# Gate products moved ahead of transposes, and one ScalarE function set for logarithm and exponential

**Profiler page.** One profiled execution on the slowest core, in us unless ns is written; L12 is line 12 of the kernel. 1 busy time (PEld: TensorE's weight loads), 2 busy tenths in 40 slices (PEclk: granted clock), 3 DMA queues, 4 the chain that ended last, 5 costly groups with the idle time before them and its releaser, 6 DMA issues.

```text
span 185.4 us, 4278 instructions
## 1 busy us (share of the span) xinstructions
PE 161.4 (87%) x1555; PEld 120.2 (65%) x1555; DVE 140.0 (76%) x355; ACT 99.1 (53%) x243; POOL 91.0 (49%) x132
## 2 busy tenths in 40 slices
PE   6689799985999988869999967799799978699993
PEld 2356466662867656538678845689699857476681
DVE  5588899996899999999999887967825811364643
ACT  8743964378465554615576469778758742500000
POOL 5455538683146894798797981752314340000000
PEclk9999999999999999969999999999999999999999
DMA  4899870000010000000000900000000000003324
GB/s 128 254 304 327 173 136 8 5 8 2 23 31 16 12 2 9 0 5 4 0 4 0 222 8 0 4 0 0 0 4 0 2 0 4 0 4 113 113 70 156
DMA packets 14100, 9.95 MB, mean 54 GB/s; under 512 B 5480, under 2 KB 14064, under 8 KB 14080
## 3 DMA queue, kind: packets, MB, share of 16 engines
q1 hardware_dynamic: 14048, 9.68, 19.7%
q10 hardware_dynamic: 32, 0.01, 0.0%
HBM read 7.39 MB, written 2.10 MB: 51 GB/s over the span
## 4 chain that ended last, share of the span: by engine, by line
PE 44%; DVE 27%; issue 9%; POOL 6%; ACT 5%; SPq 3%; DMA 2%; ACTq 0%; POOLq 0%; DVEq 0%
PE PS L1091 8%; PE PS L997 6%; PE PS L1079 4%; PE PS L951 4%; POOL SM L473 3%; PE PS L862 3%; DVE NRM L1313 2%; PE PS L826 2%; PE PS L925 2%; PE PS L908 2%; PE PS L1062 2%; DMA X<-in_x 2%; DVE W L1283 2%; DVE VM L1123 2%; DVE SS L1354 2%
## 5 line engine op out<-in xcount | busy, mean ns | idle before, releaser
L473 POOL TENSOR_TENSOR SM<-SM,neghalf 128x16 f32<-128x16 f32 x8 | 23.5, 2937 | 9.4 <-DVE SM L1305 9.4
L951 PE MATMUL PS<-MU,QKT 128*128 128x256 f32 x64 | 15.3, 381 | 0.7 <-ACT QKT L634 0.6
L590 ACT ACTIVATE D<-PS 128x512 f32<-128x512 f32 x16 | 9.4, 596 | 11.6 <-PE PS L828 10.5
L862 PE MATMUL PS<-QKT 32*128 32x128 f32 x256 | 12.1, 305 | 3.8 <-DVE W L1283 2.0
L826 PE MATMUL PS<-late,identb 128*128 128x512 bf16 x30 | 11.7, 389 | 3.5 <-ACT W L590 2.1
L1091 PE MATMUL PS<-QKT,VE 128*128 128x256 f32 x64 | 14.6, 384 | 0.0
L513 POOL TENSOR_SCALAR QKT<-QKT,DR 128x256 f32<-128x256 f32 x16 | 7.5, 478 | 14.2 <-DVE DR L1363 14.1
L862 PEld LDWEIGHTS PS<-QKT 32*128 32x128 f32 x256 | 9.0, 193 | 8.4 <-DVE W L1283 2.9
L590 ACT ACTIVATE W<-PS 128x512 f32<-128x512 f32 x16 | 9.6, 599 | 8.9 <-PE PS L828 8.5
L1091 PEld LDWEIGHTS PS<-QKT,VE 128*128 128x128 f32 x64 | 11.9, 190 | 2.7 <-DVE QKT L1449 1.2
L951 PEld LDWEIGHTS PS<-MU,QKT 128*128 128x128 f32 x64 | 11.8, 190 | 2.6 <-issue 1.1
(11 more groups left out here) (186 smaller groups left out, 444.4 us busy)
## 6 DMA issues: line engine op xcount, KB each, us to landing
X<-in_x SPq DMA_DIRECT2D x8, 256.0 KB, 4.0
C<-in_ctx SPq DMA_DIRECT2D x16, 128.0 KB, 3.6
W<-in_L_ffn_w SPq DMA_DIRECT2D x4, 512.0 KB, 7.0
out<-QKT SPq DMA_DIRECT2D x7, 256.0 KB, 2.1
MROW<-MHL SPq DMA_DIRECT2D x24, 4.0 KB
MU<-in_L_ffn_mu SPq DMA_DIRECT2D x1, 256.0 KB, 5.9
B2R<-in_L_ffn_b SPq DMA_DIRECT2D x16, 16.0 KB, 1.7
out<-QKT SPq DMA_DIRECT2D x2, 128.0 KB, 1.8
```

The lines of the kernel that those rows point to most:

```text
L473: pool.tensor_tensor(SM[:, u, 4], SM[:, u, 3], neghalf[:], ALU.pow).then_inc(gn_rs, 1)
L590: act.activation(DEC[b % 2][:, c, half:H:2, :], PS[:, arg_bank(v, half), :].rearrange("p (h i) -> p h i", h=HPC), ACT.Exp).then_inc(dec_sb, 1)
L862: mm = pe.matmul(PS[:, r, hh * P:(hh + 1) * P], QKT[rows, v, DC + hh, :], QKT[rows, v, hh, :], start=True, stop=True)
L951: mm = pe.matmul(PS[:, 1, c * ES:(c + 1) * ES], XNT[:, b % 2, k, c * P:(c + 1) * P], MU[:, k], start=(k == 0), stop=(k == DC - 1))
```

**Timings so far.**

| what | value |
|---|---|
| times of three runs | 186.61, 189.72, 190.48 us; median 189.72 us |
| profiled execution | 187.12 us, span 185.4 us |
| PE busy | 161.4 us (87%) |
| DVE busy | 140.0 us (76%) |
| ACT busy | 99.1 us (53%) |
| POOL busy | 91.0 us (49%) |
| chain that ended last | PE 44%, DVE 27%, issue 9%, POOL 6%, ACT 5% |

**Computes.**

```python
def xattn(q, k, v, Wi_w, Wi_b, Wf_w, Wf_b, gn_w, gn_b):     # q = layernorm(x), k = v = ctx
    gate_in = jnp.concatenate([q, k, v], axis=-1)
    itilde = jnp.einsum('bsd,hd->bhs', gate_in, Wi_w) + Wi_b[None, :, None]
    ftilde = jnp.einsum('bsd,hd->bhs', gate_in, Wf_w) + Wf_b[None, :, None]
    csum = jnp.cumsum(jax.nn.log_sigmoid(ftilde), axis=-1)
    Fmat = csum[..., :, None] - csum[..., None, :]
    Dtilde = jnp.where(mask, Fmat, -jnp.inf) + itilde[..., None, :]
    max_d = jnp.max(Dtilde, axis=-1, keepdims=True)
    D = jnp.exp(Dtilde - max_d)
    Ctilde = jnp.einsum('bhid,bhjd->bhij', qh, kh) * D / TAU
    maxit = jnp.maximum(jnp.abs(jnp.sum(Ctilde, axis=-1, keepdims=True)), jnp.exp(-max_d))
    Htilde = jnp.einsum('bhij,bhjd->bhid', Ctilde, vh) / (maxit + 1e-06)
    ...   # each head normalised, times gn_w, plus gn_b
def ffn(x, ...):
    xn = layernorm(x) * ln_gamma + ln_beta
    logits = einsum(l2norm(xn) * scale, l2norm(mu))          # 256 slots
    dispatch, combine = softmax(logits, tokens), softmax(logits, slots)
    h = gelu(einsum(dispatch^T xn, w1) + b1)                 # exact gelu
    return combine @ (h @ w2 + b2)
x = x + xattn(layernorm(x), ctx, ctx, ...)
x = x + ffn(layernorm(x), ...)
```

**Patch.** ScalarE loads, ahead of its first copy, a table set that holds both logarithm and exponential. On TensorE `gates(0)` and `gates(1)` move ahead of later transposes, `gate_biases` with them, `gates(3)` ahead of `qk_transposes(8)`, and one warming product and one wait (on an event that `gates(0)` now waits for) go. On VectorE `norm(7)` moves behind the gate rows of group 0.

```diff
@@ -546,6 +546,7 @@
                 if g == 1:
                     act.wait_ge(row_step, 8)
                 act.copy(GA, PS[2 * GH:4 * GH, GTB[g], 0:SEQ]).then_inc(ga_sb, 1)
+            act.preload_act_table_set("natural_log_exp_and_others")
             act.wait_ge(consts, 3)
             act.copy(REP[:], ident[:, 0:GH].unsqueeze(2).to_broadcast([P, GH, HD])).then_inc(rep_sb, 1)
             act.copy(SEL[:], ident[0:2 * H, 0:2 * H].rearrange("p (g h) -> p g h", g=2).unsqueeze(2)
@@ -729,7 +730,6 @@
                 pe.wait_ge(q_sb, t + 1)
                 pe.wait_ge(c_in[b], 16 * NC)
                 if t == 3:
-                    pe.wait_ge(wt_step, 1)
                     pe.wait_ge(b1_sb, 1)
                 if t >= 4:
                     pe.wait_ge(qk_sb, t - 3)
@@ -787,19 +787,18 @@
             pe.transpose(PS[:, 3, 96:96 + EP], B1L[:], ident[0:EP, 0:EP]).then_inc(wT_ps, 1)
             qk_transposes(0)
             qk_transposes(1)
-            warm(1)
+            gates(0)
             qk_transposes(2)
             qk_transposes(3)
-            gates(0)
+            gates(1)
+            gate_biases()
             qk_transposes(4)
             qk_transposes(5)
-            gates(1)
-            gate_biases()
             qk_transposes(6)
             qk_transposes(7)
             gates(2)
+            gates(3)
             qk_transposes(8)
-            gates(3)
             for t in range(9, 12):
                 qk_transposes(t)
             gates(4)
@@ -1244,10 +1243,10 @@
             gate_rows_a(0)
             stats(7)
             norm(6)
-            norm(7)
             dve.wait_ge(gn_zero, 2)
             gate_rows_b(0)
             gate_rows_c(0)
+            norm(7)
             floor_mu()
             split_rows(0)
             head_means(0)
```

**After the run.** Run time went down by 1.1%.

| | before | after |
|---|---|---|
| median of 20 runs | 188.18 us | 187.81 us |
| lowest to highest | 186.58 to 190.56 us | 184.66 to 193.04 us |
| ratio after / before | | 0.9888, 95% interval 0.9845 to 0.9931 |

By this ratio the change makes the kernel 1.1% faster, about 2.1 us (1.12% of 188.18 us). The ratio compares undisturbed executions and leaves out 13 of the changed kernel's 20 as slow ones, the profiled one at 193.04 us among them, but also six of 187.51 to 188.14 us, as long as some that were kept for the kernel before. Over all 20 the medians differ by only 0.37 us, and the mean goes from 188.44 us to 187.97 us. So 2.1 us is the upper end of what these executions support. Of the profile only the stretch ahead of 62 us is read here, beside a second profile of the same kernel (187.84 us, span 186.1 us) that is told as the first experiment.

What follows compares the result with a forecast made beforehand. Bound: a chain alternating VectorE's gate rows with TensorE's transposes and gate products, joined by ScalarE's decay exponentials from 38 us. Prologue 0.9 plus loop 1.6 gives 2.5 us off 189 us: 186.5 us, range 183.8 to 188.8.

Steps and rivals of the forecast that it cites:

- The loop's term: Loop, around the second logarithm: without two 1.28 us table loads TensorE's 1.76 us wait shrinks, saving 1.6 us.
- the prologue's: Prologue, up to the first cmul: earlier row results and TensorE's earlier last transposes save 0.9 us.
- the step that failed: Prologue, TensorE's two last transposes: the norm(7) they need comes near 23.9 us instead of 24.89 us.
- The 0.57 us: Prologue, VectorE's wait before 18.55 us: earlier gate products let gate rows follow norm(5), saving 0.57 us.
- The 1.45 us of norm(7): Prologue, VectorE: norm(7), 1.45 us, moves behind the gate rows, so the row results come earlier.
- 2.6 us earlier: Prologue, VectorE's row results: about 2.6 us earlier through the saved wait, logarithm load and moved norm(7); not all counts.
- strongest way to the slower side: Prologue, 7 to 15 us: without the warming product TensorE's clock falls, about 5 us of work doubles, some 191 us.

Runs made afterwards that it cites:

- the first experiment: The whole change run once more with no edit, against the kernel before: 187.84 us, ratio 0.9952 (0.9888 to 1.0016).

**Why the prediction was right in its size, and wrong about the prologue.**

**The main cause.** The gain comes from ScalarE's table loads, and the move of norm(7) behind the gate rows gives part of it back. With the common function set alone the kernel took 184.90 us, a ratio of 0.9856 (0.9782 to 0.993) to the kernel before (188.31 us in those rounds); with the new orders alone 188.94 us, ratio 0.9992. That norm(7) costs time is shown by the traces: moved by itself, on top of the function set, it put the fifth `cmul` at 49.44 us instead of 48.44 us. The times agree less sharply. With everything but the move of norm(7) the kernel took 184.20 us, ratio 0.9801 (0.9744 to 0.9859); with everything it had 0.9952 (0.9888 to 1.0016) in a repeat on another chip, but 0.9888 (0.9845 to 0.9931) in the 20 executions of the change itself, which just overlaps; and with the function set and the late norm(7) it had 0.9876, hardly more than the 0.9856 of the set alone.

**The size: in part luck.** 2.5 us were forecast and about 2.1 us measured; 186.5 us with a range of 183.8 to 188.8 us was forecast and the median was 187.81 us. The sum was taken from 189 us, while the kernel before has a median of 188.18 us over 20 runs, and over all executions the mean moved by only 0.47 us. The loop's term came out as forecast and the prologue's did not: in both profiles of the whole change the prologue was later than before (first scores at 35.54 and 37.28 us, before 32.88 us), and so was the fifth `cmul` (51.57 and 53.31 us, before 50.43 us).

**The loop: right.** It was said that two loads of 1.28 us stand ahead of a decay exponential whose arguments are ready, and that 1.6 us, not 2.56 us, are saved because the transposed heads of batch 0 come next. In two profiles of the whole change the stretch from the first scores to the fifth `cmul` took 16.03 us, before 50.43 - 32.88 = 17.55 us: 1.52 us saved. The next limit is the one that was named: ScalarE's copy of the transposed heads waited 0.45 us for TensorE before 44.45 us, and the next decay exponential stands behind it. The gain was carried on to the end: with the function set alone the fifth `cmul` was 1.99 us earlier, the span 185.4 - 183.0 = 2.4 us shorter. The Trainium skill, page "ScalarE: Activation LUTs", section "What ACT_TABLE_LOAD costs", gives about 1283 ns for a load, and the rows have 1.28 us; its further 1380 ns of drain do not show here, since the exponential ended at 20.01 us, the load began at 20.02 us and the logarithm at 21.32 us.

**The prologue: the step that failed** is the claim that norm(7), moved behind the gate rows, would be ready early enough for TensorE's last two transposes near 23.9 us, so that 0.9 us are saved. In the changed kernel norm(7) began at 27.25 us in one profile and at 25.50 us in the other; with TensorE's list as before and only norm(7) moved, at 24.95 us. TensorE then idled 0.84 to 0.85 us ahead of its last two transposes, an idle time that the kernel before doesn't have. In that kernel norm(7) was done at 23.14 us and held nobody up; what held TensorE's transposes at 24.89 us was a wait of 1.05 us for ScalarE's copies behind the logarithm. Three parts of the estimate were off:

- The 0.57 us that the earlier gate products were to save ahead of VectorE's first gate row weren't there, but for 0.23 us in one profile. That row began at 18.55 us before; with everything but the move of norm(7) it began at 18.32 us, with the warming product back in the whole change at 18.82 us, and in the whole change at 19.39 and 21.15 us. The causes differ. At 21.15 us the row had waited 2.69 us for TensorE, whose steps had the long durations until 17.5 us. At 19.39 us it waited for no gate product; VectorE itself was late, after 1.49 us of waiting for a transfer of x.
- The 1.45 us of norm(7) were counted as its cost. The 1.45 us came of an overlap: GpSimd's square of the expert matrix ran from 21.63 us to 22.66 us in the kernel before, and norm(6) took 0.70 us. Moved away, norm(7) takes 0.72 us, but the step that makes the gate row G, which now meets that square, takes 1.08 us instead of 0.41 us. So 1.45 + 0.41 = 1.86 us became 0.72 + 1.08 = 1.80 us. The rows were to come 2.6 us earlier; with the function set and the late norm(7) the last of them began at 24.62 us instead of 25.75 us, 1.13 us earlier.
- What was gained on the rows had no taker. The logarithm without its load alone let ScalarE copy tiles earlier, and brought TensorE to tile 14 at 23.80 us instead of 24.89 us and to the first scores at 31.96 us instead of 32.88 us, with the old order everywhere. That is the 0.9 us of the forecast, from the loads alone, though only 0.47 us of it are left at the fifth `cmul`; the late norm(7) turned 31.96 us into 33.41 us.

On the second of these, the Trainium skill, page "SBUF — State Buffer", section "SBUF: two separate sides", says that VectorE and GpSimd share one pair of ports, which an operation that needs it holds for its whole duration and does not divide. By that rule an operation on VectorE that needs the pair stretches when GpSimd holds it, and the traces agree in both places; the square stretched too, from 1.03 us to 1.47 us where norm(7) was late and the function set loaded. No run took the square away.

**The clock: judged in part.** The forecast named as its strongest way to the slower side that, without the warming product, TensorE might run at its lower level from 7 to 15 us, where it put 5 us of work (the profile before has 6.08 us), and called 191 us. Slow stretches did happen in the changed kernel's executions: eight steps of gates(0) took 1.94 and 1.93 us instead of 1.07 us, and the long durations lasted to 17.5 us and to 13.1 us. Their price depends on how long they last. With norm(7) left in place and the product missing, TensorE was slow until 10.9 us and the fifth `cmul` still came at 48.17 us, the earliest of all: in the kernel before TensorE has waits of 1.17 us and 0.75 us ahead of 12.2 us to give up. In the profile with the slow stretch up to 17.5 us the first gate row waited 2.69 us, and that execution took 193.04 us. A second fall was not foreseen: at 25 to 30 us, right after the wait for norm(7), the granted clock of the repeat had a mean of 0.67 and gates(6) took 1.94 us, which cost 9.59 - 8.01 = 1.58 us from tile 14 to the first scores against the same kernel with the warming product back. It showed in three of three profiles with norm(7) late and the product missing, in none of two with norm(7) late and the product kept, and not in the one with norm(7) early and the product missing. But the same three are also those whose slow start lasted longest, to 12.9 us or more, against at most 11.4 us in the others; so what must come together for the second fall is not shown.

**What stays open.** Whether the length of the first slow stretch comes of the change. The lists on TensorE are the same up to 7 us, and six of eight profiles began slow, the one with TensorE's old list and a late norm(7) among them; so the slow beginning is not due to the new order. The first short step came at 11.0 and 11.4 us with the product and at 10.9, 13.6, 13.8 and about 17.5 us without. How the fastest executions of the change, at 184.66 us, look in their prologue wasn't seen either.

**What to carry to other kernels.**

Before moving an operation out of a chain, find who else reads its result: norm(7) stood in VectorE's gate rows but also fed TensorE's last transposes, and the move made TensorE wait 0.85 us. A duration stretched by a neighbour on another engine (1.45 us against 0.70 us for the same work) doesn't leave with the operation; the next one in that place pays. Measure the parts of a change one by one: here one line gave the gain, and one other part cost 1.00 us by the fifth `cmul`.

**What the runs showed of the hardware.**

- A set with both logarithm and exponential, loaded once, served the copies, squares and exponentials too: four loads went, and a decay exponential stayed at 0.60 us (mean 596 ns on the page of both).
- In the first 5 to 17 us the granted-clock column says 1.00 in every profile, while the same eight gate-product steps take 1.07 us in some and 1.93 us in others. The column does show a fall at 25 to 30 us (0.67), and there the same steps take 1.94 us. So for the first 17 us the durations are the better sign of the level.
- A short wait can be followed by a lower clock for microseconds: 0.85 us of idle time was followed by 1.58 us lost in a repeat of the whole change, and by nothing in the two profiles with the warming product. That the wait is the cause is not shown.
- A vector operation and the GpSimd operation that it meets can both stretch: the step that makes the gate row G from 0.41 us to 1.08 us and the square from 1.03 us to 1.47 us.
- The arrival of one input transfer varies between executions enough to move a prologue: VectorE waited 0.18 us for it in one profile and 1.49 us in another.
